# Householder loop: matrix kept in its accumulating bank, the update split in two products

## The chip, the cores and the metric

The kernel runs on the 8 cores of one Trainium2 chip. Each core gets 16 of the 128 graphs; all cores get the same adjacency matrix and the same weights and each solves the same eigenproblem for itself. The time is the device time in microseconds of the slowest core, as the median over executions.

## What is computed

The input is x (128 graphs, 120 nodes, 512 features) and a symmetric adjacency matrix adj (120 by 120). Two graph layers with residuals follow a layer norm each. The first needs the eigenvectors U of the normalised Laplacian:

```python
degv = A.sum(axis=0) + A.sum(axis=1) - jnp.diagonal(A)
dinv = degv ** (-0.5)
Ln = dinv[:, None] * (jnp.diag(degv) - A) * dinv[None, :]
_, U = jnp.linalg.eigh(Ln)
agg = jnp.einsum('vn,bvd->bnd', U, features)
h = relu(agg @ W1 + b1); out = h @ W2 + b2
# a non-local block on out (theta, phi, g, softmax), batch norm, z
# result: einsum('nv,bvd->bnd', U, z) + z; then a causal graph attention layer
```

The change touches only eigh, and of it only its first part: the reduction of Ln to tridiagonal form by Householder reflections, which also gathers the product Q of the reflections.

## The kernel before

The program is a row of blocks, each with one instruction list per engine and a barrier at its end: the Laplacian; the Householder loop; the search for the eigenvalues (counting of signs over pivot tables) and the eigenvectors, beside which the first features are prepared; then the two layers for the 16 graphs in quads. All matrices of the solver are 120 by 120 in fp32, the row index on the partitions.

The loop has STEPS = 118 steps, all four engines go through it in step, and nothing in it is scheduled by a planner: the order on each engine is the order in the code, and an engine waits where the code has a wait on a semaphore. Step j works on the columns `rest` = j+1 to 119, so its row instructions shrink from 119 to 2 columns. A column of numbers is held by every partition in most places, so that a "scalar" is a [120, 1] tile with the same value in each partition. The names:

- x: the current row of the matrix, in rowx[j % 2] (`row_even`, `row_odd`), copied to all partitions. The next step's row, nxt, goes into the other one.
- VectorE: s2, the square of x (L336); xsum, the column form of x (L338); after ScalarE's root (norm, L279) the reciprocal inv (L349); nbeta (L355); the reflection's column v (vcols, L360); ab and off (L362, L364) and the reciprocal of both in one instruction (L366); vy, the product of y and x, summed (L370); cs, half, vyh, nt, nh (L373 to L382); the next row (L387): x times nt minus the scaled y; the row u (L390).
- GpSimd: alpha and xcol (L221, L223); v0, which puts the reflection's first element into the row (L227); the Q update of the step before (turn_q, L215); vcn (L232).
- TensorE: y from xcol (L252), p from v (L256), r from v and Q (L261), each a product whose stationary operand is the column broadcast, so that the result stands in all partitions. Then the matrix update in the bank ps_m: the identity times mat (L264) opens the accumulation, and two outer products of one-row operands, vn_row with u_row and u_row with vn_row (L268, L269), add to it. "Warm-ups" (L58) are products of an idle tile, 2 and 3 a step.
- ScalarE: y scaled (L287), the row vn_row (L288), the next root, the copy of ps_m into mat (L293), which the next y waits for, and q_add from r (L297).

Before the loop, VectorE's set-up ends in `begin`, for which TensorE waits with 20 warm-ups and the first row's product. After it VectorE copies the diagonals out (L395 to L398).

## Time and profile before

| what | value |
|---|---|
| median of 2 runs | 912.77 us (910.9 to 914.64) |
| the profiled execution | 911.68 us |
| its span, slowest core (7) | 909.6 us; cores 905.2 to 909.6 us |
| mean granted TensorE clock of the cores | 0.904 to 0.918 |
| busy on core 7: PE, DVE, ACT, POOL | 755.9, 705.7, 336.3, 207.5 us |
| the loop on core 7 | first L336 at 34.1 us, last at 358.2 us |
| granted clock of 34 to 70 us, cores 0 to 7 | 0.67, 1.00, 0.72, 1.00, 0.95, 1.00, 0.86, 0.62 |
| granted clock of 70 to 361 us, every core | 1.00 |

### The profile page before, as it was taken

To read this page: it belongs to the slowest core of one execution; us is meant where nothing else is said; L and a number is where in the kernel's file an instruction comes from. 1 tells how busy PE (TensorE), PEld (TensorE's weight loads), DVE (VectorE), ACT (ScalarE), POOL (GpSimd) and SP (SyncE) were. 2 spreads that over 40 slices of the span, in tenths; PEclk is the share of its full clock that TensorE was granted. 3 is DMA by queue.
4 is the path that set the end of the run, shared out by engine and by line. 5 is a ranking of instruction groups with operands and counts; after the bars stand their busy time and mean duration, and the time that the engine had idled before them with its cause. 6 is when DMAs were issued, how large, how long until landed. Compare 5 with 4: busy or idle time off the path is not lost. (4 is left out here: it accounts for less than half of the span.)

```text
span 909.6 us, 15842 instructions; the slowest of 8 cores (905.2 to 909.6 us)
## 1 busy us (share of the span) xinstructions
PE 755.9 (83%) x3886; PEld 529.6 (58%) x3886; DVE 705.7 (78%) x4874; ACT 336.3 (37%) x1057; POOL 207.5 (23%) x712
## 2 busy tenths in 40 slices
PE   0699999999999999547554866888999999999897
PEld 0476666666777776334342334445776777577575
DVE  1579999999999998999999999466367547636615
ACT  0234444444444444143350143235334433333331
POOL 0245555555444444111220011000000000000000
PEclk9859999999999999668555975899999999999999
DMA  8400000000000000012000000300000300200101
GB/s 167 100 2 1 2 3 1 2 1 2 2 3 1 2 1 3 0 47 72 22 1 0 1 0 1 87 1 0 1 0 1 87 1 1 87 1 0 43 2 44
DMA packets 11222, 18.08 MB, mean 20 GB/s; under 512 B 2441, under 2 KB 3075, under 8 KB 11131
## 3 DMA queue, kind: packets, MB, share of 16 engines
...
q14 instruction: 59, 0.48, 0.2%
...
## 5 line engine op out<-in xcount | busy, mean ns | idle before, releaser
L58 PE MATMUL hh_warm<-idle 128*128 128x256 bf16 x610 | 112.8, 287 | 21.3 <-DVE junk L308 21.3
L58 PEld LDWEIGHTS hh_warm<-idle 128*128 128x128 bf16 x610 | 52.4, 102 | 39.6 <-DVE junk L308 21.6
L641 DVE SCALAR_TENSOR_TENSOR pivot_table<-q_inv,fold_noff,pivot_table 120x12 f32<-120x12 f32 (+1 forms) x354 | 68.7, 236 | 0.0
L287 ACT ACTIVATE y_scaled<-hh_y,off_and_ab_inv 120x119 f32<-120x119 f32 (+58 forms) x118 | 36.6, 311 | 74.6 <-DVE junk_y L370 74.6
L268 PE MATMUL hh_matrix<-u_row,vn_row 1*120 1x120 f32 x236 | 56.7, 321 | 7.5 <-DVE u_row L390 4.7
L1379 POOL TENSOR_TENSOR rs<-ve,half_power 120x1 f32<-120x1 f32 x16 | 8.8, 548 | 225.3 <-DVE ve L1719 225.3
L636 DVE RECIPROCAL q_inv<-pivot_table 120x12 f32<-120x12 f32 (+1 forms) x354 | 59.6, 209 | 0.1
L279 ACT ACTIVATE hh_c_norm<-hh_c_s,half_power 120x1 f32<-120x1 f32 x118 | 34.8, 295 | 61.7 <-DVE junk L336 61.7
L252 PE MATMUL hh_y<-mat_a,hh_c_xcol 120*120 120x120 f32 x236 | 56.0, 320 | 1.2 <-POOL hh_c_xcol L223 1.2
L268 PEld LDWEIGHTS hh_matrix<-u_row,vn_row 1*120 1x120 f32 x236 | 34.4, 183 | 38.5 <-DVE u_row L390 38.5
L215 POOL TENSOR_TENSOR qt<-qt,q_add 120x120 f32<-120x120 f32 x118 | 53.0, 449 | 15.9 <-ACT q_add L297 9.5
L1077 PE MATMUL front_y<-w,front_ht 128*120 128x128 f32 x128 | 31.8, 427 | 19.2 <-ACT front_ht L1062 19.2
L252 PEld LDWEIGHTS hh_y<-mat_a,hh_c_xcol 120*120 120x120 f32 x236 | 35.1, 188 | 18.9 <-ACT mat_a L293 10.3
L264 PE MATMUL hh_matrix<-mat_a,ident 120*120 120x120 f32 x236 | 45.6, 276 | 0.0
L269 PE MATMUL hh_matrix<-vn_row,u_row 1*120 1x120 f32 x236 | 45.1, 271 | 0.0
L297 ACT ACTIVATE q_add<-hh_r,hh_c_vcn 120x120 f32<-120x120 f32 x118 | 41.9, 355 | 0.2
L293 ACT ACTIVATE mat_a<-hh_matrix 120x118 f32<-120x118 f32 (+58 forms) x118 | 25.9, 220 | 42.3 <-PE hh_matrix L269 42.3
L1077 PEld LDWEIGHTS front_y<-w,front_ht 128*120 128x120 f32 x128 | 26.9, 305 | 24.6 <-ACT front_ht L1062 24.6
L1583 ACT ACTIVATE prob<-bank,nmax 128x256 f32<-128x256 f32 x64 | 29.4, 472 | 27.5 <-DVE nmax L1691 27.5
L221 POOL TENSOR_TENSOR hh_c_alpha<-row_even,nudges 120x1 f32<-120x1 f32 x59 | 21.9, 371 | 64.7 <-DVE row_even L387 35.9
L1615 ACT ACTIVATE z_t<-bank 128x480 f32<-128x480 f32 x32 | 18.0, 576 | 48.7 <-PE bank L1499 24.1
L1188 PE MATMUL w_t<-wo_full_t,raw 128*128 128x512 f32 x64 | 31.8, 643 | 4.8 <-ACT wvo_hi L1212 2.7
...
## 6 DMA issues: line engine op xcount, KB each, us to landing
...
```

Source lines behind the costliest of these rows:

```text
L58: nc.tensor.matmul(bank[:, 0:WARM_COLUMNS], idle[:, 0:P], idle[:, 0:WARM_COLUMNS], start=True, stop=True)
L215: G.tensor_tensor(qt[:, :], qt[:, :], q_add[:, :], ALU.subtract).then_inc(hh["qt"], 1)
L252: nc.tensor.matmul(ps_y[0:N, 0:N], c["xcol"][:, 0:1].to_broadcast([N, N]), mat[:, 0:N], start=True, stop=True).then_inc(hh["y"], 1)
L264: nc.tensor.matmul(ps_m[0:N, 0:N], ident[0:N, 0:N], mat[:, 0:N], start=True, stop=False)
L268: nc.tensor.matmul(ps_m[0:N, 0:N], vn_row[:, :], u_row[:, 0:N], start=False, stop=False)
L269: nc.tensor.matmul(ps_m[0:N, 0:N], u_row[:, :], vn_row[:, 0:N], start=False, stop=True).then_inc(hh["upd"], 1)
L279: A(c["norm"][:, :], c["s2"][:, :], ACT.Sqrt, bias=keep.half_power[0:N, 4:5]).then_inc(hh["norm"], 1)
L287: A(ys[:, rest], ps_y[0:N, rest], ACT.Copy, scale=pair_inv[:, 0:1]).then_inc(hh["ys"], 1)
L297: A(q_add[:, :], ps_r[0:N, 0:N], ACT.Copy, scale=c["vcn"][:, 0:1]).then_inc(hh["qm"], 1)
L636: V.reciprocal(qinv[g][:, 0:per], table[:, i - 1, part[g]]).then_inc(s_inv[g], 1)
L641: V.scalar_tensor_tensor(table[:, i, part[g]], qinv[g][:, 0:per], fold_e2[:, i - 1:i], table[:, i, part[g]], ALU.mult, ALU.add).then_inc(s ...
L1077: last = nc.tensor.matmul(front.yb[0:N, 0:HID], htf[:, c, :], w1[:, c, :], start=(c == 0), stop=(c == DC - 1))
```

## The change

1. The bank ps_m holds minus the matrix for the whole loop: one product with minus_eye puts it there ahead of the loop, and each step only adds to it. The identity product of each step goes. The copy to mat multiplies by -1.
2. The update is put as two products with the unscaled row v: the outer product of p_row (p divided by ab, made by ScalarE from ps_p) with v, which can be done as soon as p_row and v0 are there, and the outer product of v with u, done last. Two warm-ups stand between them; there are 7 a step instead of 5.
3. y is made from xunit, the column of x divided by its norm (GpSimd), and the next row is x times gain minus y straight out of the bank of y, with no scaling by ScalarE. The rows then differ from before by a factor, which is divided out for the diagonals after the loop (unscale).
4. VectorE's small instructions change: turn and s2m are one instruction of two elements, ab and off too; the reciprocal is of ab alone; `shares` is new; cs, half, nt and nh are replaced by gain and twice_k; twice_k stands behind the next row.

The core of the diff:

```diff
+                pool.wait_ge(hh["inv"], n)
+                pool.wait_ge(hh["xcol"], n)
+                G.tensor_tensor(c["xunit"][:, :], c["xcol"][:, :], inv_row[:, j:j + 1], ALU.mult).then_inc(hh["xunit"], 1)
+
                 pool.wait_ge(hh["nbeta"], n)
-                pool.wait_ge(hh["xcol"], n)
-                G.tensor_tensor(rowx[j % 2][:, j + 1:j + 2], c["alpha"][:, :], c["nbeta"][:, :], ALU.add).then_inc(hh["v0"], 1)
+                G.tensor_tensor(rowx[j % 2][:, j + 1:j + 2], alpha, nbeta, ALU.add).then_inc(hh["v0"], 1)
                 if j:
...
-                G.tensor_tensor(c["vcn"][:, :], vcols[j % 2][:, :], pair_inv[:, 1:2], ALU.mult).then_inc(hh["vcn"], 1)
+                G.tensor_tensor(c["vcn"][:, :], vcols[j % 2][:, :], c["iab"][:, :], ALU.mult).then_inc(hh["vcn"], 1)
...
+            nc.tensor.matmul(ps_m[0:N, 0:N], minus_eye[:, :], mat[:, 0:N], start=True, stop=True)
...
+                v_row = rowx[j % 2][0:1, :]
...
-                pe.wait_ge(hh["xcol"], n)
-                nc.tensor.matmul(ps_y[0:N, 0:N], c["xcol"][:, 0:1].to_broadcast([N, N]), mat[:, 0:N],
+                pe.wait_ge(hh["xunit"], n)
+                nc.tensor.matmul(ps_y[0:N, 0:N], c["xunit"][:, 0:1].to_broadcast([N, N]), mat[:, 0:N],
                                  start=True, stop=True).then_inc(hh["y"], 1)
...
-
-                nc.tensor.matmul(ps_m[0:N, 0:N], ident[0:N, 0:N], mat[:, 0:N], start=True, stop=False)
-                warm(2)
+                warm(WARM_Q)
+
+                pe.wait_ge(hh["v0"], n)
+                pe.wait_ge(hh["p_row"], n)
+                nc.tensor.matmul(ps_m[0:N, 0:N], p_row[:, :], v_row, start=False, stop=False, skip_group_check=True)
+                warm(WARM_EARLY)
                 pe.wait_ge(hh["u"], n)
-                pe.wait_ge(hh["vn"], n)
-                nc.tensor.matmul(ps_m[0:N, 0:N], vn_row[:, :], u_row[:, 0:N], start=False, stop=False)
-                nc.tensor.matmul(ps_m[0:N, 0:N], u_row[:, :], vn_row[:, 0:N], start=False, stop=True).then_inc(hh["upd"], 1)
-                warm(3)
+                nc.tensor.matmul(ps_m[0:N, 0:N], v_row, u_row[:, :], start=False, stop=True, skip_group_check=True)\
+                    .then_inc(hh["upd"], 1)
+                warm(WARM_LATE)
...
-                act.wait_ge(hh["vy"], n)
-                A(ys[:, rest], ps_y[0:N, rest], ACT.Copy, scale=pair_inv[:, 0:1]).then_inc(hh["ys"], 1)
-                A(vn_row[:, rest], rowx[j % 2][0:1, rest], ACT.Copy, scale=pair_inv[0:1, 1:2]).then_inc(hh["vn"], 1)
+                act.wait_ge(hh["rcp"], n)
+                act.wait_ge(hh["p"], n)
+                A(p_row[:, rest], ps_p[0:1, rest], ACT.Copy, scale=c["iab"][0:1, 0:1]).then_inc(hh["p_row"], 1)
...
-                A(mat[:, left], ps_m[0:N, left], ACT.Copy).then_inc(hh["mat"], 1)
+                A(mat[:, left], ps_m[0:N, left], ACT.Copy, scale=-1.0).then_inc(hh["mat"], 1)
...
+            V.memset(p_row[:, :], 0.0)
+            V.memset(rowx[1][:, :], 0.0)
+            V.tensor_scalar(minus_eye[:, :], ident[0:N, 0:N], -1.0, None, ALU.mult)
+            V.memset(facts[:, 0:1], 1.0)
+            V.memset(parts[:, 3:4], 0.0)
+            V.memset(if_masked[:, 0:1], -2.0)
+            V.memset(if_masked[:, 1:2], HUGE)
+            V.memset(unscale[:, 0:1], 1.0)
...
-                V.reciprocal(c["inv"][:, :], c["norm"][:, :])
-                V.tensor_tensor(c["nsign"][:, :], c["norm"][:, :], c["sign"][:, :], ALU.mult).then_inc(hh["nsign"], 1)
-                dve.wait_ge(hh["s2sign"], n)
-                V.tensor_scalar(c["turn"][:, :], c["mask"][:, :], -2.0, 1.0, ALU.mult, ALU.add)
-                V.scalar_tensor_tensor(c["s2m"][:, :], c["mask"][:, :], HUGE, c["s2"][:, :], ALU.mult, ALU.add)
+                V.reciprocal(inv_row[:, j:j + 1], norm).then_inc(hh["inv"], 1)
+                V.tensor_tensor(c["nsign"][:, :], norm, c["sign"][:, :], ALU.mult).then_inc(hh["nsign"], 1)
+                dve.wait_ge(hh["mask"], n)
+                V.scalar_tensor_tensor(parts[:, 1:3], if_masked[:, :], c["mask"][:, 0:1], facts[:, 0:2],
+                                       ALU.mult, ALU.add).then_inc(hh["turn"], 1)
...
-                V.scalar_tensor_tensor(ab, c["alpha"][:, :], c["nbeta"][:, 0:1], c["s2m"][:, :],
-                                       ALU.mult, ALU.add)
-                V.tensor_tensor(off, c["turn"][:, :], c["nbeta"][:, :], ALU.mult).then_inc(hh["off"], 1)
-                dve.wait_ge(hh["off"], n)
-                V.reciprocal(pair_inv[:, :], pivot_pair[:, :, j]).then_inc(hh["rcp"], 1)
+                dve.wait_ge(hh["turn"], n)
+                V.scalar_tensor_tensor(ab_and_off, parts[:, 0:2], nbeta, parts[:, 2:4], ALU.mult, ALU.add)\
+                    .then_inc(hh["ab"], 1)
+                dve.wait_ge(hh["ab"], n)
+                V.reciprocal(c["iab"][:, :], ab).then_inc(hh["rcp"], 1)
+                dve.wait_ge(hh["rcp"], n)
+                V.tensor_scalar(shares[:, :], facts[:, 2:4], c["iab"][:, 0:1], -1.0, ALU.mult, ALU.mult)\
+                    .then_inc(hh["shares"], 1)
 
                 dve.wait_ge(hh["y"], n)
                 dve.wait_ge(hh["v0"], n)
                 V.scalar_tensor_tensor(junk_y[:, rest], ps_y[0:N, rest], 1.0, x[:, rest], ALU.mult, ALU.mult,
                                        accum_out=c["vy"][:, :]).then_inc(hh["vy"], 1)
-                dve.wait_ge(hh["rcp"], n)
-                V.tensor_tensor(c["cs"][:, :], pair_inv[:, 1:2], pair_inv[:, 0:1], ALU.mult).then_inc(hh["cs"], 1)
-                V.scalar_tensor_tensor(c["half"][:, :], pair_inv[:, 1:2], 0.5, c["nbeta"][:, :], ALU.mult, ALU.mult)
                 dve.wait_ge(hh["vy"], n)
-                V.scalar_tensor_tensor(c["vyh"][:, :], c["vy"][:, :], 0.5, pair_inv[:, 1:2], ALU.mult, ALU.mult).then_inc(hh["vyh"], 1)
-                dve.wait_ge(hh["cs"], n)
-                V.tensor_tensor(c["nt"][:, :], c["vy"][:, :], c["cs"][:, :], ALU.mult).then_inc(hh["nt"], 1)
-
+                V.tensor_tensor(c["gain"][:, :], c["vy"][:, :], c["iab"][:, :], ALU.mult).then_inc(hh["gain"], 1)
+                dve.wait_ge(hh["shares"], n)
+                dve.wait_ge(hh["gain"], n)
+                V.tensor_tensor(c["vyh"][:, :], c["gain"][:, :], shares[:, 0:1], ALU.mult).then_inc(hh["vyh"], 1)
+
+                V.scalar_tensor_tensor(nxt[:, rest], x[:, rest], c["gain"][:, 0:1], ps_y[0:N, rest],
+                                       ALU.mult, ALU.subtract).then_inc(hh["x"], 1)
                 dve.wait_ge(hh["vyh"], n)
-                dve.wait_ge(hh["p"], n)
-                V.scalar_tensor_tensor(c["nh"][:, :], ps_p[0:N, j + 1:j + 2], c["half"][:, 0:1], c["vyh"][:, :],
-                                       ALU.mult, ALU.add).then_inc(hh["nh"], 1)
-
-                dve.wait_ge(hh["ys"], n)
-                dve.wait_ge(hh["nt"], n)
-                V.scalar_tensor_tensor(nxt[:, rest], x[:, rest], c["nt"][:, 0:1], ys[:, rest],
-                                       ALU.mult, ALU.subtract).then_inc(hh["x"], 1)
-                dve.wait_ge(hh["nh"], n)
-                V.scalar_tensor_tensor(u_row[:, rest], x[0:1, rest], c["nh"][0:1, 0:1], ps_p[0:1, rest],
-                                       ALU.mult, ALU.subtract).then_inc(hh["u"], 1)
+                dve.wait_ge(hh["p_row"], n)
+                V.scalar_tensor_tensor(c["twice_k"][0:1, :], p_row[:, j + 1:j + 2], shares[0:1, 1:2], c["vyh"][0:1, :],
+                                       ALU.mult, ALU.add).then_inc(hh["twice_k"], 1)
+                dve.wait_ge(hh["twice_k"], n)
+                V.scalar_tensor_tensor(u_row[:, rest], x[0:1, rest], c["twice_k"][0:1, 0:1], p_row[:, rest],
+                                       ALU.mult, ALU.add).then_inc(hh["u"], 1)
...
-            V.tensor_copy(noff_row[:, 0:STEPS], pivot_pair[:, 0, 0:STEPS])
             V.tensor_scalar(noff_row[:, N - 2:N - 1], rowx[STEPS % 2][:, N - 1:N], -1.0, None, ALU.mult)
+            V.tensor_tensor(unscale[:, 1:STEPS + 1], inv_row[:, 0:STEPS], pivot_pair[:, 1, 0:STEPS], ALU.mult)\
+                .then_inc(s_fixed, 1)
+            V.tensor_copy(noff_row[:, 0:STEPS], pivot_pair[:, 1, 0:STEPS])
+            dve.wait_ge(s_fixed, 12)
+            V.reciprocal(unscale[:, 1:STEPS + 1], unscale[:, 1:STEPS + 1]).then_inc(s_fixed, 1)
+            dve.wait_ge(s_fixed, 13)
+            V.tensor_tensor(diag_row[:, 0:STEPS + 1], diag_row[:, 0:STEPS + 1], unscale[:, 0:STEPS + 1], ALU.mult)
+            V.tensor_tensor(noff_row[:, 0:STEPS + 1], noff_row[:, 0:STEPS + 1], unscale[:, 0:STEPS + 1], ALU.mult)
```

How a step stands in VectorE's list. Before, step 0 of the loop, from the reciprocal of the norm to the first instruction of the next step:

```order
L349 RECIPROCAL hh_c_inv<-hh_c_norm 120x1
L350 TENSOR_TENSOR hh_c_nsign<-hh_c_norm,hh_c_sign 120x1
L352 TENSOR_SCALAR hh_c_turn<-hh_c_mask 120x1
L353 SCALAR_TENSOR_TENSOR hh_c_s2m<-hh_c_mask,hh_c_s 120x1
L355 SCALAR_TENSOR_TENSOR hh_c_nbeta<-hh_c_s2sign,hh_c_inv,hh_c_nsign 120x1
...
L362 SCALAR_TENSOR_TENSOR off_and_ab<-hh_c_alpha,hh_c_nbeta,hh_c_s2m 120x1
L364 TENSOR_TENSOR off_and_ab<-hh_c_turn,hh_c_nbeta 120x1
L366 RECIPROCAL off_and_ab_inv<-off_and_ab 120x2
L370 SCALAR_TENSOR_TENSOR junk_y,hh_c_vy<-hh_y,row_even 120x119
...
L382 SCALAR_TENSOR_TENSOR hh_c_nh<-hh_p,hh_c_half,hh_c_vyh 120x1
L387 SCALAR_TENSOR_TENSOR row_odd<-row_even,hh_c_nt,y_scaled 120x119
L390 SCALAR_TENSOR_TENSOR u_row<-row_even,hh_c_nh,hh_p 1x119
```

The same stretch after the change:

```order
L372 SCALAR_TENSOR_TENSOR alpha_turn_s2m_zero<-if_masked,hh_c_mask,one_s_norm_nbeta 120x2
...
L384 SCALAR_TENSOR_TENSOR ab_and_off<-alpha_turn_s2m_zero,one_s_norm_nbeta 120x2
L387 RECIPROCAL hh_c_iab<-ab_and_off 120x1
L389 TENSOR_SCALAR shares<-one_s_norm_nbeta,hh_c_iab 120x2
L394 SCALAR_TENSOR_TENSOR junk_y,hh_c_vy<-hh_y,row_even 120x119
L397 TENSOR_TENSOR hh_c_gain<-hh_c_vy,hh_c_iab 120x1
L400 TENSOR_TENSOR hh_c_vyh<-hh_c_gain,shares 120x1
L402 SCALAR_TENSOR_TENSOR row_odd<-row_even,hh_c_gain,hh_y 120x119
L406 SCALAR_TENSOR_TENSOR hh_c_twice_k<-p_row,shares,hh_c_vyh 1x1
L409 SCALAR_TENSOR_TENSOR u_row<-row_even,hh_c_twice_k,p_row 1x119
```

Between the reciprocal and vy there is one more instruction, between vy and the next row two instead of five, and the last small one has moved from ahead of the next row to behind it. A step has 19 instructions on VectorE instead of 22.

TensorE's list, one step before:

```order
L252 MATMUL hh_y<-mat_a,hh_c_xcol 120x120
L256 MATMUL hh_p<-mat_a,v_column_even 120x120
L261 MATMUL hh_r<-qt,v_column_even 120x120
L264 MATMUL hh_matrix<-mat_a,ident 120x120
L58 MATMUL hh_warm<-idle 128x256 x2
L268 MATMUL hh_matrix<-u_row,vn_row 120x120
L269 MATMUL hh_matrix<-vn_row,u_row 120x120
L58 MATMUL hh_warm<-idle 128x256 x3
```

and after:

```order
L264 MATMUL hh_y<-mat_a,hh_c_xunit 120x120
L268 MATMUL hh_p<-mat_a,v_column_even 120x120
L273 MATMUL hh_r<-qt,v_column_even 120x120
L59 MATMUL hh_warm<-idle 128x256 x2
L279 MATMUL hh_matrix<-row_even,p_row 120x120
L59 MATMUL hh_warm<-idle 128x256 x2
L282 MATMUL hh_matrix<-u_row,row_even 120x120
L59 MATMUL hh_warm<-idle 128x256 x3
```

The product with the identity is gone, and the two products into hh_matrix, which stood side by side, have warm-ups between them; the first no longer needs u.

## Rows read from the trace of the kernel before

**Rows 1.** Busy us by engine (x instructions), TensorE clock, DMA: two stretches, core 7.

```profile
34.00:70.00 36.00, 33.83 (x163) 26.18 (x163) 29.39 (x251) 13.97 (x48) 14.79 (x49) 0.62 0.01 2
70.00:361.00 291.00, 278.90 (x1840) 200.77 (x1837) 281.56 (x2704) 139.53 (x540) 148.28 (x540) 1.00 0.01 2
```

**Rows 2.** Timeline, VectorE, one step: start us, length us, engine, line, instruction.

```profile
207.72 0.20 DVE L336 SCALAR_TENSOR_TENSOR junk<-row_odd 120x60 f32<-120x60 f32 x1
...
208.29 0.17 DVE L349 RECIPROCAL hh_c_inv<-hh_c_norm 120x1 f32<-120x1 f32 x1
...
208.97 0.21 DVE L362 SCALAR_TENSOR_TENSOR off_and_ab<-hh_c_alpha,hh_c_nbeta,hh_c_s2m 120x1 f32<-120x1 f32 x1
209.10 0.15 DVE L364 TENSOR_TENSOR off_and_ab<-hh_c_turn,hh_c_nbeta 120x1 f32<-120x1 f32 x1
209.28 0.17 DVE L366 RECIPROCAL off_and_ab_inv<-off_and_ab 120x2 f32<-120x2 f32 x1
209.37 0.22 DVE L370 SCALAR_TENSOR_TENSOR junk_y<-hh_y,row_odd 120x60 f32<-120x60 f32 x1
209.51 0.08 DVE L370 DVE_READ_ACCUMULATOR junk_y<-hh_y,row_odd 120x1 f32 x1
...
209.66 0.15 DVE L376 SCALAR_TENSOR_TENSOR hh_c_vyh<-hh_c_vy,off_and_ab_inv 120x1 f32<-120x1 f32 x1
209.73 0.15 DVE L378 TENSOR_TENSOR hh_c_nt<-hh_c_vy,hh_c_cs 120x1 f32<-120x1 f32 x1
209.84 0.22 DVE L382 SCALAR_TENSOR_TENSOR hh_c_nh<-hh_p,hh_c_half,hh_c_vyh 120x1 f32<-120x1 f32 x1
209.99 0.28 DVE L387 SCALAR_TENSOR_TENSOR row_even<-row_odd,hh_c_nt,y_scaled 120x60 f32<-120x60 f32 x1
210.19 0.26 DVE L390 SCALAR_TENSOR_TENSOR u_row<-row_odd,hh_c_nh,hh_p 1x60 f32<-1x60 f32 x1
210.38 0.20 DVE L336 SCALAR_TENSOR_TENSOR junk<-row_even 120x59 f32<-120x59 f32 x1
```

**Rows 3.** Timeline of the same step, other engines.

```profile
208.15 0.19 POOL L223 TENSOR_TENSOR hh_c_xcol<-hh_c_xsum,nudges 120x1 f32<-120x1 f32 x1
...
208.83 0.47 PE L252 MATMUL hh_y<-mat_a,hh_c_xcol 120*120 120x120 f32 x2
...
209.13 0.44 PE L256 MATMUL hh_p<-mat_a,v_column_odd 120*120 120x120 f32 x2
...
209.63 0.31 ACT L287 ACTIVATE y_scaled<-hh_y,off_and_ab_inv 120x60 f32<-120x60 f32 x1 [0.61 <-DVE junk_y L370]
```

**Rows 4.** Timeline, all engines but VectorE, a step with 4 columns left.

```profile
352.56 0.47 PE L261 MATMUL hh_r<-qt,v_column_even 120*120 120x120 f32 x2
...
352.86 0.37 PE L264 MATMUL hh_matrix<-mat_a,ident 120*120 120x120 f32 x2
...
353.07 0.38 PE L58 MATMUL hh_warm<-idle 128*128 128x256 bf16 x2
...
353.39 0.46 PE L268 MATMUL hh_matrix<-u_row,vn_row 1*120 1x120 f32 x2
...
353.69 0.37 PE L269 MATMUL hh_matrix<-vn_row,u_row 1*120 1x120 f32 x2
...
353.99 0.50 PE L58 MATMUL hh_warm<-idle 128*128 128x256 bf16 x3
354.10 0.17 ACT L293 ACTIVATE mat_a<-hh_matrix 120x4 f32<-120x4 f32 x1 [0.48 <-PE hh_matrix L269]
354.17 0.36 ACT L297 ACTIVATE q_add<-hh_r,hh_c_vcn 120x120 f32<-120x120 f32 x1
...
354.60 0.44 POOL L215 TENSOR_TENSOR qt<-qt,q_add 120x120 f32<-120x120 f32 x1 [0.20 <-ACT q_add L297]
...
355.09 0.47 PE L261 MATMUL hh_r<-qt,v_column_odd 120*120 120x120 f32 x2
```

**Rows 5.** Groups by line and shape: count, busy us, mean ns, idle before.

```profile
L1791 DVE TENSOR_SCALAR small<-small,gate 120x4 f32<-120x4 f32 x4 | 0.9, 229 | 0.1
```

37 lines of the change are left out of this document (21 added, 16 removed).

## The prediction

> **What bounds the kernel now.** I read the core table and the busy time by stretch first. The Householder loop fills 34 to 361 us of the slowest core, in a block of its own, so what a step gains or loses there goes into the total undiminished. [rows 1] give the length of a step: a step has 25 VectorE records (22 instructions and 3 accumulator reads), so 251 records are 10 steps in the first 36 us at a mean granted clock of 0.62, and 2704 are 108 steps in 291 us at 1.00, 2.69 us each.
>
> Then the timeline of one step, with 60 columns left [rows 2, 3]. Two sums of squares start 2.66 us apart, 207.72 and 210.38. The reader is to see that VectorE sets this, by the way its instructions follow each other. Where nothing is waited for, a 0.15 us instruction lets the next one in after 0.07 (209.66 to 209.73) and a 0.21 us one after 0.13 (208.97 to 209.10): length less 0.08. Where the next needs the result, the whole length and 0.03 pass: L364 ends at 209.25, the reciprocal starts at 209.28. The y product ends at 209.30 [rows 3], L370 starts at 209.37, which is also what the reciprocal's 0.09 allows: the two paths meet within a few hundredths. After it the engine hides small work behind ScalarE's scaling of y, which ends at 209.94; the next row's instruction L387 starts at 209.99, u_row 0.20 later, the next step 0.19 after that.
>
> With 4 columns left the step is 2.53 us and a ring over four engines sets it [rows 4]: r starts at 352.56 and again at 355.09, and between stand r, the identity product, two warm-ups, two outer products, the copy to mat, q_add and the Q update.
>
> **The change part by part**, on VectorE in the step of [rows 2], against the same zero.
>
> Up to nbeta only turn and s2m become one instruction of two elements, with a pointer operand: 0.13 of issue for two of 0.07. Nothing.
>
> ab and off become one (L384 after): it starts at 208.97 as L362 does, takes its 0.21, and the reciprocal now waits for the end of that: 209.21, against 209.28. It ends at 209.38. But shares is new and waits for it: 209.41. Such a TENSOR_SCALAR with a pointer takes 229 ns [rows 5], so the next starts 0.15 later. L394 (vy) starts at 209.56, 0.19 later than L370. Bounds: 0.11 if shares issues in 0.07, 0.20 otherwise.
>
> Is y there by then? It is now made from xunit. The reciprocal of the norm ends at 208.46 [rows 2], GpSimd adds 0.19 like xcol [rows 3], so y could start at 208.75, before the 208.83 at which mat lets it start now. It costs nothing, with 0.2 us in hand.
>
> From vy on: its sum is written 0.22 after its start, 209.78; gain waits for it: 209.81 to 209.96; vyh waits for gain: 209.99; the next row is issued 0.07 later, 210.06, against 209.99 now. So cs, half, nt and ScalarE's 0.31 us pass over y are gone, and these 0.12 us of gain are outweighed by the 0.19 lost before. The next row now reads y in the product's bank. L370 (bank) takes 0.22, L336 (SBUF) 0.20 on as many columns, so I add 0 to 0.02.
>
> The large term comes now. Before, nh was done ahead of the row instruction, since ps_p was there and ScalarE was being waited for. Now twice_k needs p_row and stands behind the row instruction, and u_row needs twice_k. Row at 210.06, twice_k at 210.26 (issue 0.20 as in L387 to L390), 0.22 long as L382, so u_row at 210.51, next step 0.19 later: 210.70 instead of 210.38. p_row itself is no wait: p ends at 209.57, ScalarE's copy of y took 0.31, so it is there before 209.95.
>
> **Sum of the VectorE chain: +0.32 us a step** (+0.19, -0.12, +0.25): 2.98 us. With more columns the lengths on both sides grow alike, so I take the same there.
>
> Now TensorE. The identity product goes, and one of the two outer products moves ahead; two warm-ups are added. The rows show that going from a full-height operand to a one-row operand and back costs: L264 to a warm-up 0.21 us (353.07 less 352.86), but L269 to a warm-up 0.30 and two warm-ups to L268 0.32, against 0.22 for their own columns. There were two such changes a step, there will be four. From r: second pass 0.20, two warm-ups from 0.31 to 0.53, early product at 0.63, warm-ups at 1.03, late product at 1.33, ended at 1.79. Now it is 1.50 (352.56 to 354.06). In the narrow steps, where this ring binds, 2.53 becomes 2.82: +0.29. There VectorE's own chain, with the instructions on the row some 0.05 shorter each, comes to an estimated 2.78. In the middle the ring is 2.86 and does not bind. The late product after u (0.46 and no second one) shortens the way from u to mat by 0.3 us; mat was just in time before and is early now. That saving is off the chain.
>
> A rule of the Trainium skill would turn the sum round ("VectorE: DVE Perf Modes", Rules for kernel authors, and the section on the DRAIN): it says that only the number of VectorE instructions counts, and that waits between them cost nothing. By it the 3 instructions fewer a step are a gain. The rows disagree: the same kind of instruction lets the next in after 0.07 or 0.18, by whether it waits. The same skill ("Perfetto Trace Analysis", Optimizing Scalar/DVE Operations) puts a VectorE access to PSUM at about 65 ns more than one to SBUF; by that the row instruction would cost 118 times 0.065, 7.7 us (an estimate from that page), where the pair L370 and L336 shows 0.02.
>
> **Outside the steady steps.** At half clock TensorE is busy throughout and sets the step; it loses two passes and gains two warm-ups, which are about as long, and two row changes: 0 to 0.3 us for each of 8 steps, I take 0.1. Seven small set-up instructions stand ahead of the loop's first product, 0.6 us. The five closing ones run while the block's end waits for the last Q update: nothing, and 0.7 us if that cover were gone.
>
> Total: 110 steps times 0.31 (between 0.32 and 0.29) is 34.1, plus 0.8, plus 0.6: 35.5 us. The profiled execution took 911.7 us, 909.6 of it span, and stands 1.1 under the median of 912.8. 911.7 + 35.5 = **947 us**. The likeliest case's own range: 0.24 a step (shares in 0.07, row changes half as dear) gives 940; 0.36 (p_row or a semaphore later by 0.05) and a longer half-clock stretch, 957.
>
> **The rivals.**
> Faster, by count: VectorE issues in order and the waits among its own instructions cost nothing beyond the issue. Then 3 instructions fewer at 0.07 us give 0.21 a step, 25 us: 887 us. For it speaks that the busy share of VectorE is 0.97 of the stretch [rows 1]; against it each pair with a wait in [rows 2]. It decides if u_row follows twice_k in under 0.1 us. 5 in 100. This is how the step would come out by the first rule of the Trainium skill above.
>
> Faster or equal, by the product path: y, the row and the update set the step, not VectorE's queue. The way from u to the next y is 0.3 us shorter and ScalarE's pass is gone; if this were the bound, up to 0.2 a step would be gained, 888 us. It needs the small instructions to hide behind a wait for y; in the rows VectorE has no idle time before any of them. 3 in 100 for faster.
>
> Partly hidden: twice_k and u_row cost less than the rows say (a one-partition, one-element instruction of 0.15), shares too, and the ring is not lengthened: 0.10 a step, 12 us, 924 us. 10 in 100. It decides at 0.15 a step, under which the result lies within 2%.
>
> Slower, by the clock: TensorE works about the same in a longer step, so its gaps grow, and the granted clock falls to 1.2 GHz for more of the loop. [rows 1] show the price: 3.6 us a step at a mean of 0.62 and 2.69 at 1.00. The cores of this run already differ in how long they are low after 34 us. 118 steps at about 3.9 us instead of 2.77 (327 us by 118) add 131 us: 1043; 10 us more of it is the top of my range. 4 in 100 for the large case.
>
> The forecast: 78 in 100.
>
> **How the numbers follow.** This kernel's measurement can tell about 2% from no change: under 894.5 and over 931 us. Slower holds the forecast and the clock, 0.82. Within 2% holds the partly hidden case, 0.10. Faster holds the two of that name, 0.08. The range 932 to 962 leaves out faster and within 2%, and the large clock case, 0.2 or slightly over.
>
> **What would show it.** In the changed trace: vy starting 0.1 to 0.2 us later after vcol; u_row 0.25 behind twice_k and that 0.2 behind the row; steps of about 3.0 us in the middle and 2.8 at the end, where r waits for the Q update and the late product starts the moment TensorE is free; TensorE waiting for xunit rather than mat at y. I am wrong if twice_k is over before the row instruction lets it in, if the clock in 70 to 361 is not 1.00, or if mat still releases y in the middle steps.

## The result and the profile after

| | before | after |
|---|---|---|
| median | 913.8 us (8 runs, 910.9 to 914.6) | 1092.4 us (9 runs, 1091.8 to 1093.3) |
| ratio | | 1.196 [1.195, 1.198] |
| span of the profiled run, slowest core | 909.6 us (core 7) | 1092.0 us (core 1; the others from 1087.1) |
| mean granted clock of the cores | 0.904 to 0.918 | 0.696 to 0.701 |

Some executions of a kernel on all eight cores are in a second, slower state, in which the cores of one die take longer at a lower clock; they are left out of the times here, one of run e4 below (1015.3 us) among them.

The forecast was 947 us, so 145 us are unexplained by it. The second part of the page, the span in 40 slices, tells where to look; PEclk is the granted clock in tenths.

```profile
PE   0899999999999999999855465857889999999897
DVE  1677777776766666666698999996654674764725
PEclk9755555555555555555565655955989999999999
```

The loop is the second to the twentieth slice. TensorE is busy for 8 or 9 tenths of each, at half clock, and VectorE, the bound before, has gaps. On every core the granted clock falls between 36.5 and 41.5 us and is full again only at 553 to 558 us, behind the loop, which ends at 537. Busy time by stretch says it in numbers, against [rows 1] (core 1; us by engine with instructions, granted clock, DMA share, GB/s):

```profile
34.00:70.00 36.00, 34.57 (x143) 22.89 (x142) 27.84 (x192) 9.33 (x33) 11.12 (x51) 0.57 0.03 12
70.00:540.00 470.00, 469.98 (x1868) 314.16 (x1865) 328.64 (x2412) 116.66 (x438) 147.10 (x656) 0.50 0.00 1
```

In 470 us TensorE pauses for 0.02. VectorE has 22 records a step now, so 2412 are 110 steps in the 467 us to the loop's end: 4.25 us each, where it was 2.69. The view of waits, 70 to 540 us, turns round too (waiting instruction, releaser, us in total, times, longest):

```profile
ACT mat_a L307 <- PE hh_matrix L282: 139.0, 109, 1.4
ACT p_row L302 <- PE hh_p L268: 125.9, 110, 1.4
DVE junk_y L394 <- PE hh_y L264: 106.8, 110, 1.1
```

VectorE waits 0.97 us in each step for y, and ScalarE waits for TensorE twice. The timeline of one step (TensorE rows; start us, length us) shows the ring:

```profile
304.54 0.75 PE L282 MATMUL hh_matrix<-u_row,row_even 1*120 1x120 f32 x2
...
305.23 0.82 PE L59 MATMUL hh_warm<-idle 128*128 128x256 bf16 x3
...
305.84 0.60 PE L264 MATMUL hh_y<-mat_a,hh_c_xunit 120*120 120x120 f32 x2
...
306.24 0.60 PE L268 MATMUL hh_p<-mat_a,v_column_odd 120*120 120x120 f32 x2
...
306.64 0.60 PE L273 MATMUL hh_r<-qt,v_column_odd 120*120 120x120 f32 x2
...
307.04 0.63 PE L59 MATMUL hh_warm<-idle 128*128 128x256 bf16 x2
...
307.60 0.75 PE L279 MATMUL hh_matrix<-row_odd,p_row 1*120 1x120 f32 x2
...
308.29 0.61 PE L59 MATMUL hh_warm<-idle 128*128 128x256 bf16 x2
...
308.82 0.75 PE L282 MATMUL hh_matrix<-u_row,row_odd 1*120 1x120 f32 x2
```

From late product to late product it is 4.28 us, and none of these rows has an idle time before it. Take the distances of starts. Products of full-height operands stand 0.40 apart, a warm-up takes 0.20 (three in 0.61). Two warm-ups ahead of a one-row product hold TensorE for 0.56 and 0.53 where their own time is 0.41; a one-row product ahead of a warm-up holds it for 0.69 instead of 0.40. Around the two one-row products, at the four changes of operand height, 0.15 + 0.12 + 0.29 + 0.29 = 0.85 us of the step go that way (runs e1 and e2 below show how much of it is the height). With 2 columns left it is as long as with 118, since TensorE's tiles don't shrink.

So there are two questions: why the clock doesn't come back, and what the step would cost at full clock.

### The profile page after: what moved, and what is told of

It reads as the page before. It is cut to its first block and busy times, and to the rows that moved or that the text cites. A ratio compares the mean times of both kernels' runs of the same rounds, so it can differ in the third digit from the quotient of the medians.

```text
span 1092.0 us, 15739 instructions; the slowest of 8 cores (1087.1 to 1092.0 us)
## 1 busy us (share of the span) xinstructions
PE 951.0 (87%) x3888; PEld 642.2 (59%) x3888; DVE 752.4 (69%) x4531; ACT 309.0 (28%) x939; POOL 203.2 (19%) x830
## 5 line engine op out<-in xcount | busy, mean ns | idle before, releaser
L59 PE MATMUL hh_warm<-idle 128*128 128x256 bf16 x846 | 246.7, 410 | 23.0 <-DVE junk L329 23.0
L59 PEld LDWEIGHTS hh_warm<-idle 128*128 128x128 bf16 x846 | 86.4, 128 | 87.4 <-issue 49.5
L302 ACT ACTIVATE p_row<-hh_p,hh_c_iab 1x119 f32<-1x119 f32 (+58 forms) x118 | 35.7, 302 | 135.2 <-PE hh_p L268 135.2
L264 PE MATMUL hh_y<-mat_a,hh_c_xunit 120*120 120x120 f32 x236 | 71.3, 404 | 1.1 <-POOL hh_c_xunit L233 1.1
L264 PEld LDWEIGHTS hh_y<-mat_a,hh_c_xunit 120*120 120x120 f32 x236 | 62.3, 317 | 9.6 <-POOL hh_c_xunit L233 1.4
L293 ACT ACTIVATE one_s_norm_nbeta<-one_s_norm_nbeta,half_power 120x1 f32<-120x1 f32 x118 | 34.7, 294 | 99.7 <-DVE junk L357 99.7
L279 PE MATMUL hh_matrix<-row_odd,p_row 1*120 1x120 f32 x118 | 44.3, 477 | 0.0
L282 PE MATMUL hh_matrix<-u_row,row_odd 1*120 1x120 f32 x118 | 44.3, 477 | 0.0
L282 PE MATMUL hh_matrix<-u_row,row_even 1*120 1x120 f32 x118 | 44.0, 474 | 0.1
L279 PE MATMUL hh_matrix<-row_even,p_row 1*120 1x120 f32 x118 | 43.9, 473 | 0.2 <-ACT p_row L302 0.2
```

The source lines that it names most:

```text
L59: nc.tensor.matmul(bank[:, 0:WARM_COLUMNS], idle[:, 0:P], idle[:, 0:WARM_COLUMNS], start=True, stop=True)
L264: nc.tensor.matmul(ps_y[0:N, 0:N], c["xunit"][:, 0:1].to_broadcast([N, N]), mat[:, 0:N], start=True, stop=True).then_inc(hh["y"], 1)
L279: nc.tensor.matmul(ps_m[0:N, 0:N], p_row[:, :], v_row, start=False, stop=False, skip_group_check=True)
L282: nc.tensor.matmul(ps_m[0:N, 0:N], v_row, u_row[:, :], start=False, stop=True, skip_group_check=True)\
L293: A(norm, s2, ACT.Sqrt, bias=keep.half_power[0:N, 4:5]).then_inc(hh["norm"], 1)
L302: A(p_row[:, rest], ps_p[0:1, rest], ACT.Copy, scale=c["iab"][0:1, 0:1]).then_inc(hh["p_row"], 1)
```

## The experiments

Twelve runs of eleven kernels. A step's content is given as passes of full-height operands, passes of one-row operands, and warm-ups.

### Why the clock stays low

Two theories stood when the first four runs were planned. In their expectations "gap theory" is that the four changes of operand height leave TensorE standing and so keep the clock down, and "work theory" that the identity product is missing. A third, "height theory" (what TensorE does with one-row operands does not count towards the clock), was formed only from these four and is tested in the next group. **Run e1_full_height** gives both outer products full-height operands, no other change: p and u stand in partition 0 of a tile of zeros, and v is read from all partitions, which hold it anyway.

```diff
+    u_full, p_full = sb("u_row", [N, N]), sb("p_row", [N, N])
+    u_row, p_row = u_full[0:1, :], p_full[0:1, :]
...
+            V.memset(u_full[:, :], 0.0)
+            V.memset(p_full[:, :], 0.0)
...
-                v_row = rowx[j % 2][0:1, :]
+                v_row = rowx[j % 2][:, :]
...
-                nc.tensor.matmul(ps_m[0:N, 0:N], p_row[:, :], v_row, ...
+                nc.tensor.matmul(ps_m[0:N, 0:N], p_full[:, :], v_row, ...
...
-                nc.tensor.matmul(ps_m[0:N, 0:N], v_row, u_row[:, :], ...
+                nc.tensor.matmul(ps_m[0:N, 0:N], v_row, u_full[:, :], ...
```

> The changed kernel, but both outer products take full-height operands (p and u in partition 0 of a 120-row tile of zeros, v from all partitions), so that TensorE never goes from a full-height to a one-row operand and back. The values are the same. Gap theory (the changed step stays at 1.2 GHz because the four row-height changes leave TensorE standing between products, four times a step): the changes cost nothing now, a step at 1.2 GHz takes about 3.7 us instead of 4.28, the clock comes back to 1.00 within some tens of us, and then the step is VectorE's chain of about 3.0 us: 935 to 950 us. Work theory (what is missing at 1.2 GHz is the identity product, which two idle-tile warm-ups do not replace): the clock stays at 0.50, steps of about 3.7 us, about 1025 us.

**Run e2_no_mid_warm** drops the two warm-ups between the products:

```diff
-WARM_Q, WARM_EARLY, WARM_LATE = 2, 2, 3
+WARM_Q, WARM_EARLY, WARM_LATE = 2, 0, 3
```

> The changed kernel without the two warm-ups between the early and the late product: 5 warm-ups a step and two row-height changes, as before. Gap theory: a step at 1.2 GHz loses 0.43 us of warm-ups and 0.3 to 0.4 of changes, about 3.5 us, and the clock may come back; if it does, 940 us, if not, about 1000. Work theory: less work still on TensorE, the clock stays at 0.50, steps of 3.5 us, about 1000 us.

**Run e3_identity_back** puts an identity product, whose result nobody reads, in the place of the two warm-ups behind r:

```diff
-                warm(WARM_Q)
+                nc.tensor.matmul(ps_w[0:N, 0:N], ident[0:N, 0:N], mat[:, 0:N], start=True, stop=True)
```

> The changed kernel with the product of the identity and mat put back, into the warm-up bank, in place of the two warm-ups behind r; its result is not used. Gap theory: the same row-height changes, so steps of 4.3 us at 0.50 and 1090 us. Work theory: the clock comes back to 1.00 within some tens of us, 945 us.

**Run e4_before_mid_warm** gives the kernel before two warm-ups between its outer products, hence four changes of height:

```diff
                 nc.tensor.matmul(ps_m[0:N, 0:N], vn_row[:, :], u_row[:, 0:N], start=False, stop=False)
+                warm(2)
```

> The kernel before with two warm-ups put between its two outer products, so that it too has four row-height changes and 7 warm-ups a step, and nothing else of the change. Gap theory: once the clock falls near 37 us a step takes about 4.6 us and the clock stays at 0.50 to the end of the loop on every core, over 1100 us. Work theory: the identity product is there, the clock comes back as before, and the two warm-ups cost at most 0.4 us a step at 1.00: 920 to 960 us.

Measured: e1 988.8 us (1.082 [1.077, 1.087]), e2 999.0, e3 1089.1, e4 966.0; e2, e3 and e4 are one execution each. The busy time by stretch, 70 to 350 us, of e1, core 7:

```profile
70.00:350.00 280.00, 226.87 (x1385) 152.26 (x1386) 255.81 (x1796) 88.48 (x327) 109.04 (x490) 1.00 0.01 1
```

Of e2, core 7, TensorE never idle and at half clock:

```profile
70.00:350.00 280.00, 279.98 (x1209) 215.17 (x1209) 246.57 (x1770) 87.34 (x322) 109.04 (x484) 0.50 0.00 1
```

Of e3, core 3, the same:

```profile
70.00:350.00 280.00, 279.96 (x1119) 202.52 (x1119) 201.90 (x1448) 72.48 (x263) 88.42 (x396) 0.50 0.00 1
```

One warning on this column: on core 1 of e3 it stands at 1.00 from 33 to 480 us, with steps of 4.25 us as on the other cores, which show 0.50. The fall is missing from that core's record. The same holds for core 4 of e11 below until 75 us, and in five of the nine other executions of the changed kernel for one or two cores (a mean of 0.935 where the others have 0.70, in the same time). A granted clock is therefore read here together with the length of the step.

Of e4, core 0, at full clock:

```profile
70.00:350.00 280.00, 267.78 (x1673) 174.97 (x1672) 238.71 (x2203) 115.91 (x440) 119.07 (x440) 1.00 0.01 2
```

With full-height operands alone the clock is 1.00 on all cores, low for 3.4 us at most after 36 us, and 103.7 us are back. The 935 to 950 us expected were missed by some 40 for another reason, which the section on the step at full clock finds. TensorE then is idle for 53 of 280 us, more than in any kernel at 0.50, so idle time as such is not what keeps the clock down. Work falls with e3: 8 full-height and 4 one-row passes as before, and 0.50. E2 came out as both theories allowed, at 0.50. E4 goes against the gap theory, which had it over 1100 us: with four changes of height the clock came back after 10 to 14 us, core 7 never lost it, and the step at full clock was 3.2 us.

The runs also test the prices of the low step. E2's is 3.46 us, 0.82 less than 4.28, which is the sum of what it leaves out (0.41 + 0.12 + 0.29). But its rows (core 7) show that the price isn't one of changes alone:

```profile
208.44 0.75 PE L279 MATMUL hh_matrix<-row_odd,p_row 1*120 1x120 f32 x2
208.98 0.60 PE L282 MATMUL hh_matrix<-u_row,row_odd 1*120 1x120 f32 x2
209.52 0.82 PE L59 MATMUL hh_warm<-idle 128*128 128x256 bf16 x3
```

The first one-row product holds TensorE for 0.54 ahead of the second, where the height doesn't change, and the second for 0.54 ahead of the warm-ups: 0.14 more than its own time each, instead of 0.29 once. And e1 has a piece at half clock with full height throughout (core 7):

```profile
37.85 0.72 PE L283 MATMUL hh_matrix<-u_row,row_even 120*120 120x120 f32 x2
38.36 0.85 PE L59 MATMUL hh_warm<-idle 128*128 128x256 bf16 x3
39.00 0.68 PE L265 MATMUL hh_y<-mat_a,hh_c_xunit 120*120 120x120 f32 x2
39.48 0.61 PE L269 MATMUL hh_p<-mat_a,v_column_odd 120*120 120x120 f32 x2
```

An outer product ahead of warm-ups holds it for 0.51 there, three warm-ups ahead of y for 0.64, and y for 0.48. A whole low step would be about 3.8 us (an estimate: 0.48 + 0.40 + 0.40 + 0.43 + 0.51 + 0.43 + 0.51 + 0.64, the two 0.43 as the pair at 37.42). So of the 0.85 us some 0.5 go with the height, and the rest comes with alternating warm-ups and fp32 products.

The next group asks whether it is how much TensorE streams from full-height operands, of which one-row products are no part. **Run e5_more_warm** keeps the one-row operands and adds work of full height to the changed kernel, four more warm-ups:

```diff
-WARM_Q, WARM_EARLY, WARM_LATE = 2, 2, 3
+WARM_Q, WARM_EARLY, WARM_LATE = 6, 2, 3
```

> The changed kernel, outer products of one row as it has them, with 6 warm-ups behind r instead of 2 (11 a step). Height theory (the clock stays at 1.2 GHz because too little of what TensorE streams in a step has full-height operands; one-row products do not make up for it): the four more warm-ups bring the clock back to 1.00 soon after it has fallen, and the step is then VectorE's 3.4 us of run e1 or a little more: 985 to 1010 us, faster than the changed kernel although TensorE has more to do. Gap theory (the four row-height changes keep it down): the clock stays at 0.50, steps of 4.28 plus 0.85, about 1190 us.

**Run e8_before_less_warm** takes three warm-ups out of the kernel before:

```diff
-                warm(3)
+                warm(0)
```

> The kernel before without its three warm-ups behind the outer products: a step has 12 passes, 2 warm-ups and two row-height changes. Height theory: with three full-height warm-ups fewer, the kernel before too stays at 1.2 GHz from the first fall to the end of the loop, on most cores, with steps of about 3.3 us: 970 us. Gap theory: no row-height change is added and TensorE's step gets denser at 1.2 GHz, so the clock comes back as before: 905 to 915 us.

**Run e7_before_full_height** gives the kernel before full-height operands, as e1 did:

```diff
+    u_full, vn_full = sb("u_row", [N, N]), sb("vn_row", [N, N])
+    u_row, vn_row = u_full[0:1, :], vn_full[0:1, :]
...
+                nc.tensor.matmul(ps_m[0:N, 0:N], vn_full[:, :], u_full[:, 0:N], start=False, stop=False)
+                nc.tensor.matmul(ps_m[0:N, 0:N], u_full[:, :], vn_full[:, 0:N], start=False, stop=True)...
```

> The kernel before with full-height operands in its two outer products (vn and u in partition 0 of a 120-row tile of zeros), nothing else. Height theory: no core stays at 1.2 GHz for more than about 7 us after 34 us, where the slowest cores of before stay 20 to 27, worth up to 6 us; and the narrow steps, which the ring over TensorE sets, lose two row-height changes of 0.09 us: down to VectorE's 2.45, worth 0.05 to 0.08 us in 50 steps, 3 us. Together 903 to 909 us. Gap theory gives the same second part only: 910. If height costs anything on TensorE: 915 or more.

**Run e11_less_warm_full_height** is e7 and e8 together.

> Run e8 (the kernel before without its three last warm-ups, which stayed at 1.2 GHz for the whole loop, 1034 us) with full-height operands in its outer products as in run e7. Height theory: the height alone brings the clock back soon after the first fall, 905 to 912 us, as run e7, although TensorE gets no more instructions than in run e8. Rival (the number of warm-ups decides): the clock stays at 0.50, about 1000 us.

Measured: e5 990.3 us and e8 1033.7 (one execution each), e7 908.1 (0.997 [0.994, 1.000]), e11 915.3 (1.001 [0.999, 1.003]). The same stretch of e5, core 7:

```profile
70.00:350.00 280.00, 270.74 (x1711) 180.71 (x1709) 254.64 (x1797) 88.00 (x325) 108.72 (x489) 1.00 0.01 2
```

Of e8, core 0:

```profile
70.00:350.00 280.00, 256.28 (x1037) 201.30 (x1035) 202.35 (x1850) 98.94 (x370) 102.80 (x370) 0.50 0.00 1
```

Of e11, core 4:

```profile
70.00:350.00 280.00, 237.56 (x1451) 173.53 (x1450) 269.90 (x2587) 134.46 (x517) 142.53 (x517) 1.00 0.01 2
```

E5 is the plainest: TensorE gets more to do than in the changed kernel, nothing is taken away, and it is 102 us faster, since all cores hold 1.00 through the loop; none of them lost the clock at all, so e5 shows that more work holds it, not that it brings it back. E8 shows the opposite in the kernel before: 17 products a step (passes and warm-ups) become 14, and the clock is 0.50 from about 40 to 495 us on every core. Its step of 3.78 us was expected at 3.3 and the whole at 970: the height theory had the clock right there and the size wrong. Height alone turns that round (e11 against e8, the same instructions): 118 us. In e11 the clock does come back, but late: on cores 2 and 5 it never fell, on the others it was low for 20 to 38 us (38 on core 4, by its steps of 3.6 us); with that it came out a little above the 905 to 912 expected. In one table:

| kernel | full-height passes, one-row passes, warm-ups a step | clock, 70 to 350 us | us |
|---|---|---|---|
| before | 8, 4, 5 | 1.00 | 913.8 |
| after | 6, 4, 7 | 0.50 | 1092.4 |
| e2 | 6, 4, 5 | 0.50 | 999.0 |
| e3 | 8, 4, 5 | 0.50 | 1089.1 |
| e8 | 8, 4, 2 | 0.50 | 1033.7 |
| e4 | 8, 4, 7 | 1.00 | 966.0 |
| e5 | 6, 4, 11 | 1.00 | 990.3 |
| e1 | 10, 0, 7 | 1.00 | 988.8 |
| e7 | 12, 0, 5 | 1.00 | 908.1 |
| e11 | 12, 0, 2 | 1.00 | 915.3 |

Three pairs differ in one thing: after and e1 in height, e8 and e11 in height, after and e5 in warm-ups of full height. Before and e3 have the same counts, not the same order, and differ in clock: where the one-row passes stand, and how long the step is at half clock, matters too, and the runs don't take those two apart. Nor do they say what it is about the height that counts, since both operands of a product were changed together. The Trainium skill ("TensorE: Matmul & The Clock Gate", The HAM clock gate and HAM oscillation) has the clock gated by how busy TensorE has been, and warns of idle gaps. Read as the time in which it has work, the traces of this case contradict that: it is busy for 469.98 of 470 us at 0.50, and for 227 of 280 at 1.00 in e1.

### What the step costs at full clock

At full clock the changed kernel's step is 3.40 us (e1, 60 to 70 columns), where the prediction had 2.98. The timeline of e1, a step with 66 columns left, VectorE:

```profile
223.03 0.47 DVE L385 SCALAR_TENSOR_TENSOR ab_and_off<-alpha_turn_s2m_zero,one_s_norm_nbeta 120x2 f32<-120x2 f32 x1
223.54 0.16 DVE L388 RECIPROCAL hh_c_iab<-ab_and_off 120x1 f32<-120x1 f32 x1
223.74 0.23 DVE L390 TENSOR_SCALAR shares<-one_s_norm_nbeta,hh_c_iab 120x2 f32<-120x2 f32 x1
223.87 0.22 DVE L395 SCALAR_TENSOR_TENSOR junk_y<-hh_y,row_odd 120x66 f32<-120x66 f32 x1
```

and GpSimd:

```profile
222.91 0.19 POOL L237 TENSOR_TENSOR row_odd<-alpha_turn_s2m_zero,one_s_norm_nbeta 120x1 f32<-120x1 f32 x1 [0.19 <-DVE one_s_norm_nbeta L377]
223.05 0.44 POOL L222 TENSOR_TENSOR qt<-qt,q_add 120x120 f32<-120x120 f32 x1
```

ab and off in one instruction take 0.47 us, where such an instruction took 0.21 (L362 in [rows 2]), and it ends at 223.50, as GpSimd's Q update does at 223.49. Either it is the length of a two-element form with these operands, or the two collide. **Run e6_split_ab** is e1 with ab and off as two instructions of one element, and the reciprocal waiting for ab alone:

```diff
-                ab, ab_and_off = pivot_pair[:, 0, j:j + 1], pivot_pair[:, :, j]
+                ab, off = pivot_pair[:, 0, j:j + 1], pivot_pair[:, 1, j:j + 1]
...
-                V.scalar_tensor_tensor(ab_and_off, parts[:, 0:2], nbeta, parts[:, 2:4], ALU.mult, ALU.add)\
-                    .then_inc(hh["ab"], 1)
+                V.scalar_tensor_tensor(ab, alpha, nbeta, parts[:, 2:3], ALU.mult, ALU.add).then_inc(hh["ab"], 1)
+                V.tensor_tensor(off, parts[:, 1:2], nbeta, ALU.mult)
```

> Run e1 with ab and off as two instructions of one element again, ab first, the reciprocal waiting for ab alone. In run e1 the two-element instruction takes 0.47 us where it stands beside GpSimd's Q update and 0.21 in the first step, where there is none. Collision theory: ab takes 0.21 beside the update too, a step loses 0.26 us: 3.14 in the middle, 958 us. Length theory (two elements in this form simply take this long at full clock): the same 0.2 us go, but also in step 0. Neither (the reciprocal waits for something else that ends with the Q update): the reciprocal starts where it did, no change, 988 us.

Measured: 989.6 us (1.082 [1.069, 1.095]), the same as e1. One element takes the same 0.47, still to the end of the Q update, so it is neither the form nor off. Both theories of the expectation had the 0.26 us coming back and were wrong; its third outcome, no change, came, though not for the reason given there: the reciprocal waits for ab, and ab is held. **Run e9_q_update_later** is e1 with the Q update behind GpSimd's wait for vcol:

```diff
+                pool.wait_ge(hh["vcol"], n)
                 if j:
                     turn_q(j - 1)
-                pool.wait_ge(hh["vcol"], n)
```

> Run e1 with GpSimd's Q update begun only when v is there (its wait for vcol moved ahead of it). In runs e1 and e6 the update follows v0 on GpSimd without a gap, begins 0.02 us after VectorE's ab, and ab, of one element or of two, ends with the update: 0.47 us instead of 0.21; in the kernel before the update waits for ScalarE and begins 0.13 us after. Collision theory: with the gap, ab takes 0.21 again and a step loses 0.26 us: 3.14 in the middle, 958 us. Rival (ab waits for something the update needs too, or GpSimd's work simply costs VectorE that much wherever it lies): the 0.26 us turn up in another instruction of VectorE, 985 us or more.

Measured: 959.1 us (1.049 [1.047, 1.052]), 29.6 below e1. Its timeline, VectorE with 61 columns left:

```profile
223.87 0.20 DVE L358 SCALAR_TENSOR_TENSOR junk<-row_even 120x61 f32<-120x61 f32 x1
...
224.45 0.16 DVE L370 RECIPROCAL norm_inv_row<-one_s_norm_nbeta 120x1 f32<-120x1 f32 x1
...
224.77 0.22 DVE L377 SCALAR_TENSOR_TENSOR one_s_norm_nbeta<-hh_c_s2sign,norm_inv_row,hh_c_nsign 120x1 f32<-120x1 f32 x1
...
225.19 0.21 DVE L385 SCALAR_TENSOR_TENSOR ab_and_off<-alpha_turn_s2m_zero,one_s_norm_nbeta 120x2 f32<-120x2 f32 x1
...
225.77 0.21 DVE L395 SCALAR_TENSOR_TENSOR junk_y<-hh_y,row_even 120x61 f32<-120x61 f32 x1
...
226.03 0.16 DVE L398 TENSOR_TENSOR hh_c_gain<-hh_c_vy,hh_c_iab 120x1 f32<-120x1 f32 x1
226.29 0.16 DVE L401 TENSOR_TENSOR hh_c_vyh<-hh_c_gain,shares 120x1 f32<-120x1 f32 x1
226.37 0.28 DVE L403 SCALAR_TENSOR_TENSOR row_odd<-row_even,hh_c_gain,hh_y 120x61 f32<-120x61 f32 x1
226.55 0.20 DVE L407 SCALAR_TENSOR_TENSOR hh_c_twice_k<-p_row,shares,hh_c_vyh 1x1 f32<-1x1 f32 x1
226.79 0.27 DVE L410 SCALAR_TENSOR_TENSOR u_row<-row_even,hh_c_twice_k,p_row 1x61 f32<-1x61 f32 x1
226.99 0.20 DVE L358 SCALAR_TENSOR_TENSOR junk<-row_odd 120x60 f32<-120x60 f32 x1
```

and GpSimd:

```profile
225.34 0.44 POOL L222 TENSOR_TENSOR qt<-qt,q_add 120x120 f32<-120x120 f32 x1
```

ab takes 0.21 again, and the step is 3.12. So it was the collision, and in these runs a tenth of a microsecond decides it: where ab starts 0.02 ahead of the update it is held to the update's end, 0.15 ahead it isn't. In the kernel before it stood 0.11 ahead, in a step with about 100 columns, and was not held either. VectorE there:

```profile
91.82 0.21 DVE L362 SCALAR_TENSOR_TENSOR off_and_ab<-hh_c_alpha,hh_c_nbeta,hh_c_s2m 120x1 f32<-120x1 f32 x1
```

GpSimd there:

```profile
91.93 0.47 POOL L215 TENSOR_TENSOR qt<-qt,q_add 120x120 f32<-120x120 f32 x1
```

The Trainium skill ("SBUF — State Buffer", SBUF: two separate sides) says that a VectorE instruction with two inputs in SBUF and a GpSimd one that reads SBUF lock the same port pair, and that the second waits for the first's whole length. ab has such inputs; the reciprocal, shares and vy, which run beside the update in e9 unhindered, read one tensor there. The trace agrees in that, but not in the order: by its rows ab starts first in e1, by 0.02 us, and is the one that is held. A row of before doesn't fit either. GpSimd in the step of [rows 2]:

```profile
209.10 0.45 POOL L215 TENSOR_TENSOR qt<-qt,q_add 120x120 f32<-120x120 f32 x1
```

L364, with two inputs in SBUF, starts with it and takes its 0.15. So what is shown is that ab is held to the update's end and isn't when the update is moved; when an instruction gets the ports stays open.

**Run e10_shares_later** is e9 with shares moved behind vy:

```diff
-                dve.wait_ge(hh["rcp"], n)
-                V.tensor_scalar(shares[:, :], facts[:, 2:4], c["iab"][:, 0:1], -1.0, ALU.mult, ALU.mult)\
-                    .then_inc(hh["shares"], 1)
...
                                        accum_out=c["vy"][:, :]).then_inc(hh["vy"], 1)
+                dve.wait_ge(hh["rcp"], n)
+                V.tensor_scalar(shares[:, :], facts[:, 2:4], c["iab"][:, 0:1], -1.0, ALU.mult, ALU.mult)\
+                    .then_inc(hh["shares"], 1)
```

> Run e9 with shares behind the vy instruction instead of ahead of it. The prediction's sum has vy 0.15 us later for it. Chain theory (VectorE's queue sets the step, each instruction by its place in it): vy starts 0.14 us earlier, gain waits for vy 0.26 and for the issue of shares 0.30, so the step gains 0.10 to 0.11 us: 12 to 13 us less than run e9, 945 us. Product-path rival (y is not there earlier): the step stays, VectorE waits for TensorE before vy, as run e9.

Measured: 934.4 us (1.022 [1.020, 1.025]), 24.8 below e9, twice what was expected. VectorE with 58 columns left:

```profile
223.82 0.21 DVE L385 SCALAR_TENSOR_TENSOR ab_and_off<-alpha_turn_s2m_zero,one_s_norm_nbeta 120x2 f32<-120x2 f32 x1
224.06 0.16 DVE L388 RECIPROCAL hh_c_iab<-ab_and_off 120x1 f32<-120x1 f32 x1
224.15 0.22 DVE L392 SCALAR_TENSOR_TENSOR junk_y<-hh_y,row_odd 120x58 f32<-120x58 f32 x1
224.30 0.23 DVE L395 TENSOR_SCALAR shares<-one_s_norm_nbeta,hh_c_iab 120x2 f32<-120x2 f32 x1
224.43 0.15 DVE L398 TENSOR_TENSOR hh_c_gain<-hh_c_vy,hh_c_iab 120x1 f32<-120x1 f32 x1
```

From ab to vy it is 0.33, in e9 0.58. shares had cost its issue (0.14) and the wait for the reciprocal (0.20 instead of 0.09). Behind vy both vanish: gain has to wait for vy's sum anyway and starts 0.28 after vy, 0.26 in e9.

### The version that beats both

**Run e12_before_full_height** is the kernel of e7 again, in more rounds.

> Run e7 once more, for its interval against the kernel before: 0.994 to 1.000 there. Height theory: the gain is that of the 1.2 GHz stretch after 34 us on the slowest cores and of the row-height changes in narrow steps, 3 to 7 us: a ratio of 0.993 to 0.997. If it was chance, 1.000.

Measured: 908.2 us (0.994 [0.993, 0.995]), 5.6 us under the kernel before by that ratio. That is small, under 1%, but the interval leaves out 1, which e7's own (0.994 to 1.000) did not quite do. In e7 the clock was low for 7 us at most after 34 us, and the narrow steps take 2.48 us where [rows 4] have 2.53.

## Why the prediction was wrong

It had the sign and missed the size: 947 us in a range up to 962, measured 1092. The sign was no luck, since the changed kernel is slower by 45 us at full clock too, but most of the time lies in a step that the sum left nearly empty. What is between the two kernels, by the runs:

| part | us | from |
|---|---|---|
| clock and changes of height | 104 | after, e1 |
| ab held by the Q update | 30 | e1, e9 |
| the rest of VectorE's chain | 45 | e9, before |

The parts are taken off in this order. Of the first, nearly all is the clock: e5, at full clock with the one-row products in place, takes 990.3 us where e1 takes 988.8. The second shows only at full clock; in the low step above, ab takes 0.21 from 304.82 on, and the update starts at 305.88.

**The step that failed** is in the part outside the steady steps: "it loses two passes and gains two warm-ups, which are about as long, and two row changes: 0 to 0.3 us for each of 8 steps, I take 0.1". It took over from [rows 1] that the clock comes back after some ten steps. In the changed kernel it came back on no core: some 116 low steps, not 8. Two parts of the change were put back one at a time, and neither was enough: e2, with five warm-ups and neighbouring one-row products again, and e3, with an identity product again, both stay at 0.50. Full height (e1) or four more warm-ups (e5) gave 1.00. The clock was a rival, at 4 in 100 and 1043 us, and its place was right, but both of its terms were off. Its reason was gaps between TensorE's instructions; e1 has the most idle time and full clock. Its price, 3.9 us, was the low step of before; the changed kernel's can be added up. On core 7 the kernel before took 3.85 us a low step; less 0.40 for the identity product, plus 0.41 for two warm-ups, plus 0.12 and 0.29 for two changes of height is 4.27, and 4.28 was measured. The last two are prices from the trace after; the low steps of before, where the one-row products are neighbours, would have given 0.14 in place of 0.29. The same sum holds in e4, which adds 0.41 and those two to the kernel before: 4.67, and 4.68 was measured on core 0. (The rival's 131 us are 133 by its own terms.) In the prediction's own sum, 118 steps at 4.28 instead of 2.77 are 178 us, 1090 in all. So even the rival at its full chance had missed; it needed the low step written out as a ring on TensorE, as was done for the narrow steps, from a stretch at the same clock.

**The VectorE chain.** e9 is the changed kernel at full clock and without the collision, which is what the prediction summed up. Against the same zero, starts in e9 less those of [rows 2]:

| stretch | before | e9 | forecast | measured |
|---|---|---|---|---|
| to ab | 1.25 | 1.32 | 0 | +0.07 |
| ab to vy | 0.40 | 0.58 | +0.19 | +0.18 |
| vy to the next row | 0.62 | 0.60 | -0.12 | -0.02 |
| row to u | 0.20 | 0.42 | +0.25 | +0.22 |
| u to the next step | 0.19 | 0.20 | 0 | +0.01 |
| step | 2.66 | 3.12 | +0.32 | +0.46 |

The two large terms were right to 0.03 us: shares ahead of vy, and twice_k and u in a row behind the next row. The two small ones were not. nbeta starts 0.32 behind the reciprocal of the norm instead of 0.27 (before, in the step of [rows 2]):

```profile
208.56 0.21 DVE L355 SCALAR_TENSOR_TENSOR hh_c_nbeta<-hh_c_s2sign,hh_c_inv,hh_c_nsign 120x1 f32<-120x1 f32 x1
```

With the 0.01 by which the reciprocal itself is later, that makes it 0.06 late; it stands behind a pair of waits for instructions just ahead (inv and nsign). And vyh starts 0.26 behind gain, where 0.18 was taken (0.15 long, and 0.03): it too has two waits now (that the second wait is the cause was not tried in either place). Together with the collision, 0.26 a step and in no term of the sum, these are 0.40 of the 0.42 us between 2.98 and 3.40. The forecast of 35.5 us stands against 45 for e9, which by itself would have been in the range: 959.

**The bank.** The next row from the product's bank takes 0.28 (L403), as from SBUF in [rows 2]: no 0.065 us more.

**The rule on counting** ("VectorE: DVE Perf Modes", Rules for kernel authors, of the Trainium skill): 19 instructions instead of 22 made the step 0.46 longer at full clock, and e10, with the same count as e9, is 24.8 us faster by the place of one instruction. The rival built on it falls (its sign was u following twice_k in under 0.1 us; in e9 it is 0.24). So do "by the product path" (in e1 y is ready and VectorE sets the step) and "partly hidden", which needed the step to grow by less than 0.15.

**What would have shown it**: the prediction named the clock in 70 to 361 not being 1.00 as a sign that it is wrong. That is what happened.

**Left open**: what divides before (1.00) from e3 (0.50), with the same counts of passes; which operand's height it is that counts; why e11 needs up to 38 us to get the clock back; and what decides between ab, which is held, and L364, which isn't. None of these was tried.
